# The masks of two score blocks issued together in a first attention

## Chip, cores and metric

The kernel runs on one core of one Trainium2 chip. The metric is the device time of one execution in microseconds. The kernel before took 2025.93 us, the median of 3 runs (2025.61 to 2030.34).

The core has five engines, each with its own instruction queue: TensorE (PE in the profile; its weight loads are shown apart as PEld), VectorE (DVE), ScalarE (ACT), GpSimd (POOL) and SyncE (SP, here only for DMA). They meet through semaphores: an instruction can wait for a count that another engine's instruction raises. TensorE's results go to PSUM, eight banks of 512 f32 columns on each of 128 partitions.

## Reference

The input x has 8 sequences of 512 tokens with 128 channels. Four layers follow, each as `x = x + layernorm(f(layernorm(x)))`:

- a first attention with 16 heads of 64 over 4 key/value heads, rotary positions and a causal mask;
- a mixture of 8 experts (two chosen per token) beside a shared one, with hidden width 512;
- a second attention with 16 heads of 8, without a mask;
- a mixture of 4 experts, two chosen per token.

The part that the change touches:

```
att = jnp.einsum('bhtd,bhsd->bhts', q, k) / math.sqrt(D)
mask = jnp.tril(jnp.ones((T, T), dtype=bool))
att = jnp.where(mask, att, -jnp.inf)
att = jax.nn.softmax(att, axis=-1)
y = jnp.einsum('bhts,bhsd->bhtd', att, v)
```

## The kernel before

The four layers are called a, b, c and d. A sequence passes through them one after another, and the layers of different sequences run beside each other: the first attention of sequence i + 1 is interleaved with the experts of an earlier one (`phase_a`), the experts of layer b with the second attention (`phase_b`). The order on each engine is written out by hand in its own function, and semaphores tie the queues together. Nothing reorders the instructions later.

Inside a first attention, `a_scores(b, h)` on TensorE computes the scores of head h. The 512 query tokens are four blocks i = 0 to 3 of 128. By causality block i needs only its first 128 (i + 1) keys, so the score blocks are 128, 256, 384 and 512 columns wide. Each goes to its own PSUM bank, u % 4 with u = 4 h + i, by three matmuls that add up:

- the mask (L557): the last 128 columns get a bf16 identity times a bf16 triangle of large negative numbers, which starts the sum;
- the first product (L559): the queries `qs` as the stationary operand, `ks1` as the moving one, in f32r (a 4-byte format);
- the second product (L560): the same queries, `ks2` as the moving one. It raises `a_s`.

The queries and keys are split into a high and a low part that lie in different halves of the partitions, which is why there are two products. Since the bank of a block is the bank of the same block of the head before, the mask waits for that head's exponential (`a_exp`, L555).

The main loop, `a_main` on TensorE, runs over s = 1 to 18: the scores of head s, half of the value products of an earlier pair of heads (L583), and the ten transposes of the normalised probabilities of head s - 1 (L574), which wait for `a_pn`. The output projection (L593) comes in pieces at the end. Head 0's scores are issued before that, between pieces of expert work.

VectorE takes, for each s, the row maxima of blocks 0 and 1 (L1350, each waits for `a_s`), normalises head s - 1 (L1355, L1359, behind the exponentials of that head), then takes the maxima of blocks 2 and 3. On even s it copies a pair's values out (L1365). At s = 13 and 14 it also does the statistics and the scaling of the next layer's norm (L1285, L1289, L1308).

ScalarE computes the four exponentials of a head (L1070). Each also leaves its row sum through an accumulator read, which the profile shows as an instruction of its own (ACTIVATION_READ_ACCUMULATOR). It then copies the transposed probabilities out of PSUM (L1084, L1086), for the value products.

In the words below, a head's blocks are numbered 0 to 3 by their width, and "the third attention" is that of the third sequence.

Of the kernel before, what the change touches and what calls it, by code (L numbers as in the profile page):

```python
# [13 lines left out]
P = 128  # L14
NSEQ, T, C = 8, 512, 128
NB = T // P
# [9 lines left out]
UNITS = H0 * NB  # L26
# [8 lines left out]
HALVES = (slice(0, NB // 2), slice(NB // 2, NB))  # L35
# [65 lines left out]
def sandwich_kernel(nc, io):  # L101
    with ExitStack() as ctx:
# [9 lines left out]
        def sb(name, shape, dt=F32):  # L112
            t = nc.alloc_sbuf_tensor_at(name, shape, dt, offset=top[0])
            top[0] += size(shape, dt)
            return t
# [12 lines left out]
        def sem(name):  # L128
            return ctx.enter_context(nc.semaphore(name))

        ps = ctx.enter_context(nc.psum_tensor("ps", [P, 8, 512], F32))
# [7 lines left out]
        ident, identb, maskb = sb("ident", [P, P]), sb("identb", [P, P], BF16), sb("maskb", [P, P], BF16)  # L139
# [19 lines left out]
        qs = nc.alloc_sbuf_tensor_at("qs", [P, H0, T], F32R, offset=r_q[0])  # L159
# [4 lines left out]
        ks1 = nc.alloc_sbuf_tensor_at("ks1", [P, KV0, T], F32R, offset=r_k[0])  # L164
        ks2 = nc.alloc_sbuf_tensor_at("ks2", [P, KV0, T], F32R, offset=r_k[0] + 8192)
# [62 lines left out]
        a_s = sem("a_s"); a_nm = sem("a_nm"); a_exp = sem("a_exp")  # L228
# [263 lines left out]
        def _(pe):  # L492
# [47 lines left out]
            def a_scores(b, h):  # L540
                if h == 0:
                    pe.wait_ge(a_prod, 5 * b + 5)
                    pe.wait_ge(a_v, 2 * b + 2)
                    pe.wait_ge(a_kst0, 16 * KSTACK_DMAS * b + 16 * KSTACK_DMAS)
                if h == H0 // KV0:
                    pe.wait_ge(a_kst, 16 * KSTACK_DMAS * b + 16 * KSTACK_DMAS)
                if h % 4 == 0:
                    pe.wait_ge(a_qst[h // 4], 16 * QSTACK_DMAS * b + 16 * QSTACK_DMAS)
                for i in range(NB):
                    u = NB * h + i  # L550
                    n = P * (i + 1)
                    if u >= 4:
                        pe.wait_ge(a_exp, UNITS * b + u - 3)
                    q = qs[:, h, P * i:P * i + P]
                    s = ps[:, u % 4, 0:n]  # L555

                    pe.matmul(ps[:, u % 4, n - P:n], identb[:], maskb[:], start=True, stop=False,  # L557
                              skip_group_check=True)
                    pe.matmul(s, q, ks1[:, h // 4, 0:n], start=False, stop=False, skip_group_check=True)  # L559
                    pe.matmul(s, q, ks2[:, h // 4, 0:n], start=False, stop=True,  # L560
                              skip_group_check=True).then_inc(a_s, 1)

            def a_main(b, k=None, n=None):

# [34 lines left out]
                for s in range(1, H0 + 3):  # L599
                    if s < H0:  # L600
                        a_scores(b, s)
                    j = (s - 3) // 2
                    if s >= 3 and s % 2:
                        pe.wait_ge(a_pt, H0 * b + 2 * j + 1)
                        pe.wait_ge(a_pt_first, (H0 // 2) * b + j + 1)
                        if j > 0:
                            pe.wait_ge(a_yt, (H0 // 2) * b + j)
                        if j == 0 and k == "d":
                            pe.wait_ge(f_acc[k], E1 * n + E1 - 1)
                        weighted_values(j, (0, 3))  # L610
                    if s >= 3 and s % 2 == 0:
                        pe.wait_ge(a_pt, H0 * b + 2 * j + 2)
                        weighted_values(j, (1, 2)).then_inc(a_y_ps, 1)
                    if s == 1 and k == "b":
                        pe.wait_ge(f_acc[k], FFN[k]["n"] * n + FFN[k]["n"])
                    if s == H0:
                        if isinstance(b, int) and b == 0:
                            pe.wait_ge(s_wf, 16 * len(LATER))
                        pe.wait_ge(a_exp, UNITS * b + UNITS)
                        project(range(2))  # L620
                    if s <= H0:
                        transposes(s - 1)
                    if s == H0:
                        pe.wait_ge(a_yt, (H0 // 2) * b + H0 // 2 - 2)
                        project(range(2, H0 // 2 - 2))
                    if s == H0 + 1:
                        pe.wait_ge(a_yt, (H0 // 2) * b + H0 // 2 - 1)
# [179 lines left out]
            def phase_a(a, k, n):  # L807
# [33 lines left out]
                for what, e, m in pieces[NF:-NB]:  # L841
                    piece(k, n, what, e, m)
                a_scores(a, 0)
                for what, e, m in pieces[-NB:]:
                    piece(k, n, what, e, m)
# [173 lines left out]
            for p in range(1 + NG):  # L1019
                a_pair(0, p)  # L1020
            a_scores(0, 0)
            a_main(0)
            pe.wait_ge(res_done["a"], 1)
# [741 lines left out]
```

## Time and profile before

| | value |
|---|---|
| median of 3 runs | 2025.93 us |
| the profiled execution | 2028.65 us |
| its span | 2026.6 us |
| mean granted TensorE clock | 0.972 |
| TensorE (PE) busy | 1915.4 us, 95% of the span |
| weight loads (PEld) busy | 1199.8 us, 59% |
| VectorE (DVE) busy | 1295.9 us, 64% |
| ScalarE (ACT) busy | 1136.7 us, 56% |
| GpSimd (POOL) busy | 269.9 us, 13% |
| chain that ended last | PE 72%, DVE 16%, ACT 6%, issue 4% |
| of it, L559 and L560 | 3% each |

The profile is one execution of the program. The chain that ended last is followed back from the last instruction: at each step to what released it, or to the instruction before it on its engine. A step's time in the chain is what it adds, so it is shorter than the duration that the timeline records for the same instruction: matmuls overlap, and a recorded duration holds the way of the last column through the array too. "Issue" is time in which an engine waited for nothing that the profile shows.

### The profile page before, as it was taken

What the parts mean: (1) busy time and instruction counts of PE and PEld (TensorE: products, weight loads), DVE (VectorE), ACT (ScalarE), POOL (GpSimd) and SP (SyncE); (2) the same over time, 40 slices, a digit from 0 to 9 for tenths busy, and PEclk for the clock granted to TensorE, in tenths of its full rate; (3) what the DMA queues carried; (4) which work ended last, traced back from release to release, by engine and by line L of the source; (5) the groups of instructions that cost most, each with busy time, mean ns of one, the idle gap of its engine ahead of it and who ended that gap; (6) DMA issues with size and microseconds to landing.
All of it is one profiled execution on the core that took longest, in us unless ns stands there. A gap on an engine that the chain in (4) does not pass through costs nothing.

```text
span 2026.6 us, 32037 instructions
## 1 busy us (share of the span) xinstructions
PE 1915.4 (95%) x12232; PEld 1199.8 (59%) x12232; DVE 1295.9 (64%) x3123; ACT 1136.7 (56%) x2145; POOL 269.9 (13%) x401
## 2 busy tenths in 40 slices
PE   4999999999999999999999999999999999998997
PEld 2657666466664666636665477645666466663535
DVE  4872766388573885648765676647867388573633
ACT  2844653748537674466645576474753757437452
POOL 4030010040101301021010301004010030101001
PEclk7999999999999999999999999999999999999879
DMA  5716000053000610007000160004400052000000
GB/s 173 248 58 177 1 6 1 1 141 89 11 1 1 187 43 11 1 22 208 1 11 1 63 167 6 6 1 123 107 11 1 1 174 56 6 1 1 1 1 11
DMA packets 45938, 107.95 MB, mean 53 GB/s; under 512 B 7117, under 2 KB 8154, under 8 KB 45274
## 3 DMA queue, kind: packets, MB, share of 16 engines
q1 hardware_dynamic: 45114, 103.81, 18.0%
q8 instruction: 97, 1.59, 0.3%
q0 software_dynamic: 672, 2.10, 0.3%
q14 instruction: 55, 0.45, 0.1%
HBM read 61.85 MB, written 44.04 MB: 52 GB/s over the span
## 4 chain that ended last, share of the span: by engine, by line
PE 72%; DVE 16%; ACT 6%; issue 4%; POOL 1%; DMA 1%; SPq 0%; DVEq 0%; POOLq 0%; ACTq 0%
PE ps L764 17%; PE ps L756 16%; PE ps L574 6%; PE ps L583 6%; PE ps L559 3%; PE ps L724 3%; ACT pt L1110 3%; PE ps L593 3%; PE ps L560 3%; DVE pb L1359 2%; PE ps L681 2%; DVE nm L1350 2%; PE ps L705 2%; DVE acc L1513 1%; DVE prods L1336 1%
## 5 line engine op out<-in xcount | busy, mean ns | idle before, releaser
L1122 ACT ACTIVATE hid<-ps,f0b 128x512 f32<-128x512 f32 x288 | 196.5, 688 | 308.1 <-PE ps L756 288.4
L1070 ACT ACTIVATE pb<-ps,nm 128x128 f32<-128x128 f32 (+3 forms) x512 | 268.6, 532 | 134.9 <-DVE nm L1350 134.2
L1404 DVE TENSOR_REDUCE nm<-ps 128x4 f32<-128x2048 f32 x112 | 256.4, 2290 | 62.4 <-PE ps L681 62.4
L764 PEld LDWEIGHTS ps<-f0w,hid 128*128 128x128 f32 x2304 | 271.8, 192 | 41.3 <-issue 38.5
L764 PE MATMUL ps<-f0w,hid 128*128 128x128 f32 x2304 | 289.6, 279 | 0.0
L1350 DVE TENSOR_REDUCE nm<-ps 128x1 f32<-128x128 f32 (+3 forms) x512 | 232.8, 484 | 65.0 <-PE ps L560 58.8
L756 PE MATMUL ps<-xta,f0w 128*128 128x512 f32 x504 | 240.2, 608 | 2.2 <-ACT xta L1047 2.2
L378 POOL TENSOR_SCALAR rstd<-mv 128x2 f32<-128x2 f32 x128 | 28.0, 218 | 1573.5 <-DVE mv L1289 1571.0
L1110 ACT ACTIVATE pt<-ps 128x1024 f32<-128x1024 f32 x224 | 210.0, 1024 | 11.7 <-PE ps L709 11.2
L559 PE MATMUL ps<-ks,qs 128*128 128x128 f32 (+3 forms) x512 | 202.4, 397 | 0.0
L1513 DVE SCALAR_TENSOR_TENSOR acc<-ps,comb,acc 128x128 f32<-128x128 f32 x416 | 116.8, 343 | 125.0 <-PE ps L764 124.7
L574 PE MATMUL ps<-ident,pb 128*128 128x128 f32 x1280 | 168.5, 279 | 7.7 <-DVE pb L1359 7.7
L560 PE MATMUL ps<-ks,qs 128*128 128x128 f32 (+3 forms) x512 | 167.1, 326 | 0.0
L1359 DVE TENSOR_SCALAR pb<-pb,rsum 128x128 f32<-128x128 f32 (+3 forms) x512 | 163.1, 382 | 4.5
L574 PEld LDWEIGHTS ps<-ident,pb 128*128 128x128 f32 x1280 | 140.1, 142 | 41.5 <-DVE pb L1359 32.4
L583 PE MATMUL ps<-ptt,v 128*64 128x512 f32 (+3 forms) x1024 | 164.3, 444 | 0.0
L1122 ACT ACTIVATE hid<-ps,f1b 128x512 f32<-128x512 f32 x128 | 87.2, 687 | 116.5 <-PE ps L756 103.0
L756 PEld LDWEIGHTS ps<-xta,f0w 128*128 128x128 f32 x504 | 88.4, 191 | 92.1 <-issue 81.7
L724 PE MATMUL ps<-pt,vs 128*9 128x512 f32 x896 | 117.1, 595 | 15.7 <-ACT pt L1110 10.7
L557 PE MATMUL ps<-maskb,identb 128*128 128x128 bf16 x512 | 117.7, 230 | 14.8 <-DMA qs<-rotated 7.9
L764 PEld LDWEIGHTS ps<-f1w,hid 128*128 128x128 f32 x1024 | 119.0, 192 | 15.4 <-issue 8.8
L764 PE MATMUL ps<-f1w,hid 128*128 128x128 f32 x1024 | 122.5, 277 | 3.7 <-ACT hid L1122 2.8
(178 smaller groups left out, 2753.6 us busy)
## 6 DMA issues: line engine op xcount, KB each, us to landing
qs<-rotated SPq DMA_DIRECT2D x128, 256.0 KB, 5.0
rotated<-hi SPq DMA_DIRECT2D x40, 512.0 KB, 4.2
rotated<-lo SPq DMA_DIRECT2D x40, 512.0 KB, 4.1
ks<-rotated SPq DMA_DIRECT2D x64, 192.0 KB, 6.0
f0w<-f0w SPq DMA_DIRECT2D x2, 2304.0 KB
ks<-rotated SPq DMA_DIRECT2D x64, 64.0 KB, 2.0
x<-x SPq DMA_DIRECT2D x9, 256.0 KB, 2.6
f1w<-f1w SPq DMA_DIRECT2D x2, 1024.0 KB
```

Source lines behind the costliest of these rows:

```text
L559: pe.matmul(s, q, ks1[:, h // 4, 0:n], start=False, stop=False, skip_group_check=True)
L560: pe.matmul(s, q, ks2[:, h // 4, 0:n], start=False, stop=True, skip_group_check=True).then_inc(a_s, 1)
L574: last = pe.transpose(ps[:, bank, col:col + P], pb[:, h % 2, SEG[i] + P * kb:SEG[i] + P * kb + P], ident[:])
L583: last = pe.matmul(ps[64 * s:64 * s + 64, 7, P * kb:T], v0[:, kb, D0 * kv:D0 * kv + D0], ptt[:, (2 * j + s) % 3, TSEG[kb]:TSEG[kb] + n], s ...
L756: pe.matmul(ps[:, up_bank(k, b, u), :], g["w1"][:, e, m * P:m * P + P], xt_tile(k, b)[:], start=True, stop=True).then_inc(f_h[k], 1)
L764: last = pe.matmul(ps[:, y_bank(k, b, e), m * P:m * P + P], hid[e % 2][:, f, m * P:m * P + P], g["w2"][:, e, f, :], start=(f == 0), stop=( ...
L1070: act.activation(pb[:, h % 2, SEG[i]:SEG[i] + n], ps[:, u % 4, 0:n], ACT.Exp, bias=nm[:, u % 8:u % 8 + 1], accum_out=sums[:, h % 2, i:i + ...
L1110: act.activation(pt1[:, w % 4], ps[:, bank:bank + 2, :], ACT.Exp, scale=SC1).then_inc(c_exp, 1)
L1122: act.activation(hid[e % 2][:, m, :], ps[:, up_bank(k, b, u), :], ACT.Gelu_apprx_tanh if k == "b" else ACT.Gelu, bias=g["b1"][:, e, m:m + ...
L1350: dve.tensor_reduce(nm[:, u % 8:u % 8 + 1], ps[:, u % 4, 0:P * (u % NB + 1)], AX_X, ALU.max, negate=True).then_inc(a_nm, 1)
L1359: last = dve.tensor_scalar(seg, seg, rsum[:, h % 2, i:i + 1], None, ALU.mult)
L1404: dve.tensor_reduce(nm1[:, i, :, hq], ps[:, 0:GROUPS, :], AX_X, ALU.max, negate=True).then_inc(c_nm, 1)
```

## The change

The loop over the four blocks of a head becomes two halves of two blocks (`HALVES` holds the slices 0 to 1 and 2 to 3). In each half the masks of both blocks are issued first, then the two products of one block, then those of the other. The semaphores, their counts, the banks and the operands stay. Each mask keeps its own wait.

```diff
-                for i in range(NB):
-                    u = NB * h + i
-                    n = P * (i + 1)
-                    if u >= 4:
-                        pe.wait_ge(a_exp, UNITS * b + u - 3)
-                    q = qs[:, h, P * i:P * i + P]
-                    s = ps[:, u % 4, 0:n]
-
-                    pe.matmul(ps[:, u % 4, n - P:n], identb[:], maskb[:], start=True, stop=False,
-                              skip_group_check=True)
-                    pe.matmul(s, q, ks1[:, h // 4, 0:n], start=False, stop=False, skip_group_check=True)
-                    pe.matmul(s, q, ks2[:, h // 4, 0:n], start=False, stop=True,
-                              skip_group_check=True).then_inc(a_s, 1)
+                for half in HALVES:
+                    for i in range(NB)[half]:
+                        u = NB * h + i
+                        n = P * (i + 1)
+                        if u >= 4:
+                            pe.wait_ge(a_exp, UNITS * b + u - 3)
+                        pe.matmul(ps[:, u % 4, n - P:n], identb[:], maskb[:], start=True, stop=False,
+                                  skip_group_check=True)
+                    for i in range(NB)[half]:
+                        u = NB * h + i
+                        n = P * (i + 1)
+                        q = qs[:, h, P * i:P * i + P]
+                        s = ps[:, u % 4, 0:n]
+
+                        pe.matmul(s, q, ks1[:, h // 4, 0:n], start=False, stop=False, skip_group_check=True)
+                        pe.matmul(s, q, ks2[:, h // 4, 0:n], start=False, stop=True,
+                                  skip_group_check=True).then_inc(a_s, 1)
```

On TensorE one head of the main loop stands in the queue before as follows (`ks_95` and `ks_96` are `ks1` and `ks2`; the last number is the width):

```order
L557 MATMUL ps<-maskb,identb 128x128 [waits a_exp]
L559 MATMUL ps<-ks_95,qs 128x128
L560 MATMUL ps<-ks_96,qs 128x128
L557 MATMUL ps<-maskb,identb 128x128 [waits a_exp]
L559 MATMUL ps<-ks_95,qs 128x256
L560 MATMUL ps<-ks_96,qs 128x256
L557 MATMUL ps<-maskb,identb 128x128 [waits a_exp]
L559 MATMUL ps<-ks_95,qs 128x384
L560 MATMUL ps<-ks_96,qs 128x384
L557 MATMUL ps<-maskb,identb 128x128 [waits a_exp]
L559 MATMUL ps<-ks_95,qs 128x512
L560 MATMUL ps<-ks_96,qs 128x512
```

A mask stands ahead of every first product. The same head on TensorE in the changed kernel, where the mask is L555, the first product L563 and the second L564:

```order
L555 MATMUL ps<-maskb,identb 128x128 [waits a_exp] x2
L563 MATMUL ps<-ks_95,qs 128x128
L564 MATMUL ps<-ks_96,qs 128x128
L563 MATMUL ps<-ks_95,qs 128x256
L564 MATMUL ps<-ks_96,qs 128x256
L555 MATMUL ps<-maskb,identb 128x128 [waits a_exp] x2
L563 MATMUL ps<-ks_95,qs 128x384
L564 MATMUL ps<-ks_96,qs 128x384
L563 MATMUL ps<-ks_95,qs 128x512
L564 MATMUL ps<-ks_96,qs 128x512
```

The first products of blocks 1 and 3 now follow a second product, and the masks of these blocks follow a mask. On the other engines nothing moves.

## Rows read from the trace of the kernel before

**Rows 1.** Chain of waits, one head of the third attention; columns: start us, us, step

```profile
461.76 0.06 PE ps L557
461.82 0.12 PE ps L559
461.93 0.11 PE ps L560
462.04 0.07 PE ps L557
462.12 0.17 PE ps L559
462.29 0.12 PE ps L560
462.41 0.07 PE ps L557
462.48 0.23 PE ps L559
462.71 0.18 PE ps L560
462.88 0.07 PE ps L557
462.95 0.29 PE ps L559
463.24 0.24 PE ps L560
463.48 1.23 PE ps L583 x8
464.71 1.24 PE ps L574 x10
```

**Rows 2.** Busy time by stretch; columns: stretch, its length, five engines, granted clock, DMA share, GB/s

```profile
46.90:50.20 3.30, 3.28 (x13) 2.29 (x13) 2.42 (x8) 1.68 (x6) 0.00 (x0) 0.50 1.06 220
215.20:218.50 3.30, 3.30 (x13) 2.24 (x13) 2.89 (x10) 3.30 (x10) 0.00 (x0) 0.50 0.00 0
461.60:503.47 41.87, 41.87 (x303) 28.63 (x301) 34.23 (x95) 33.74 (x96) 0.00 (x0) 1.00 0.29 76
```

**Rows 3.** Chain of waits, the router's matmuls of 8 moving columns, third sequence

```profile
542.11 0.79 PE ps L783 x8
```

**Rows 4.** Chain of waits, head 1 of the first attention; last row from the timeline

```profile
46.41 0.47 ACT pb L1070 x2
...
46.92 0.29 PE ps L557
...
49.19 0.13 PE ps L557
49.32 0.53 PE ps L559
49.85 0.43 PE ps L560
...
47.12 0.20 ACT L1070 ACTIVATION_READ_ACCUMULATOR pb<-ps,nm 128x1 f32 x1
```

**Rows 5.** Groups by line and shape; columns: count, busy us, mean ns, idle before

```profile
L557 PEld LDWEIGHTS ps<-maskb,identb 128*128 128x128 bf16 x512 | 50.0, 98 | 47.6 <-issue 29.0 <-ACT pb L1070 11.5
L559 PEld LDWEIGHTS ps<-ks,qs 128*128 128x128 f32 x512 | 103.6, 202 | 1.4
```

**Rows 6.** Timeline, block 3's exponential and block 2's next mask, third attention

```profile
503.63 0.19 ACT L1070 ACTIVATION_READ_ACCUMULATOR pb<-ps,nm 128x1 f32 x1
...
504.12 0.23 PE L557 MATMUL ps<-maskb,identb 128*128 128x128 bf16 x1
```

**Rows 7.** Timeline (rows with a line's operation) and chain, both ends of the third attention

```profile
460.45 1.31 PE L574 MATMUL ps<-ident,pb 128*128 128x128 f32 x10 [0.77 <-DVE pb L1359]
...
500.63 0.29 PE ps L559
...
504.31 0.42 DVE nm L1350
...
515.22 1.31 PE L574 MATMUL ps<-ident,pb 128*128 128x128 f32 x10 [0.27 <-DVE pb L1359]
```

## Prediction

> **What bounds the kernel now.** I read the shares of busy time first, then the chain of waits through one first attention, then the timeline at its two ends. TensorE is busy nearly everywhere, so the question is in which stretches its own queue sets the end, and with what. In the middle of a first attention it does: the chain of one head lies wholly on TensorE, mask (L557), first product (L559), second product (L560), four times over [rows 1], and then the value products and transposes. It is busy for all 41.87 us of that stretch, at a granted clock of 1.00 (2.4 GHz) [rows 2].
>
> The reader should compare three kinds of step in [rows 1]. For the blocks of 256, 384 and 512 columns the second product adds 0.12, 0.18 and 0.24 us to the chain, the first 0.17, 0.23 and 0.29: 0.05 more each time for the same columns and the same stationary operand. The mask adds 0.07, and 0.06 behind the transposes. In the 128-column block both products add 0.11 to 0.12, though the steps of the wider blocks (0.06 for each further 128 columns) say that 128 columns alone are worth 0.06.
>
> One explanation fits all of these: the 128 x 128 f32 stationary operand takes about 0.11 us to load, this load begins when the matmul ahead begins to stream, and a matmul ahead that streams for only 0.05 to 0.06 us leaves 0.05 of it bare. Matmuls of only 8 moving columns with such an operand come at 0.79 / 8 = 0.10 us each [rows 3], so the load sets the pace without any long stream and without one result being added to another. A stretch at clock 0.50 (1.2 GHz) [rows 2] shows everything doubled: first product 0.53, second 0.43, mask 0.13 [rows 4]. The excess is 0.10, so the load follows the granted clock too.
>
> The Trainium skill (TensorE: Matmul & The Clock Gate, LDWEIGHTS) gives a load as columns over 1.2 GHz, 107 ns for 128 columns. At full clock the trace agrees (0.10 to 0.11). At half clock such a load would just fit under a mask that streams for 107 ns and the first product would carry no excess; the trace has 0.10 there, so the sum goes by the rows.
>
> **The change, part by part.** No matmul, weight load, wait or DMA is added or removed. What changes is who stands ahead of whom.
>
> - *First product of block 1.* It stood behind a mask of 128 columns; now it stands behind the second product of block 0, also 128 columns. The cover is as short as before, so it stays at 0.17: gain 0. The bounds: 0 by the steps of block 0 (0.11 behind a product of 128 columns), 0.05 if the excess were not the load but something that a mask leaves behind.
> - *First product of block 3.* It stood behind a mask; now it stands behind the 384-column second product of block 2, which lasts 0.18 and covers the 0.11 of the load. It should fall from 0.29 to 0.24: gain 0.05 per head.
> - *First products of blocks 0 and 2.* Still behind a mask: 0.
> - *The second mask of each pair.* It stood behind a product and now stands behind a mask. Such a pair is not in the trace. The nearest row is the mask of block 1, behind a product of only 128 columns: 0.07. I take 0.07 again, gain 0. Lower bound of its cost: 0.053, the stream of 128 columns as half of the 0.11 above, which would give back 0.017 twice a head. Upper bound: its recorded load of 98 ns [rows 5] fully bare ahead of that stream, 0.15, which would cost 0.08 twice a head.
> - *The waits.* The mask of block 1 now has to see the ScalarE exponential of the previous head's block 1 before block 0's products can go, and the mask of block 3 that of block 3 before block 2's. Behind them on the queue stand two products each, and VectorE's maxima wait for those. In a steady head the exponential of block 3, its accumulator read included, ends at 503.63 + 0.19 = 503.82; the mask of block 2 starts at 504.12 [rows 6], so the moved mask is due at 504.19. It has 0.37 us of slack, and block 1's has more. Hidden.
>
> How many heads lie on the chain? In the third attention the first head whose 0.29 stands on it is at 462.95 [rows 1] and the last at 500.63 [rows 7]. By [rows 1], a head is 12 TensorE steps of 1.73 us in all, plus 1.23 and 1.24 for the value products and transposes: 4.2 us. So (500.63 - 462.95) / 4.2 + 1 = 10 heads. Each of the eight attentions shows the same count.
>
> The others do not pay. Ahead of them, heads 0 to 2 wait on the chain exponential, normalise, transpose: the transposes at 460.45 start behind a TensorE idle of 0.77 that ends with VectorE's normalisation [rows 7]. That gap swallows both the gain of those heads and the delay that the new waits put into head 2. Behind them, from 504.31 VectorE alone carries the chain, since it also takes the next norm's work, and TensorE stands idle 0.27 before the transposes at 515.22 [rows 7]. Three more heads are lost there. What is left is 10 of 16 heads: 10 x 8 x 0.05 = 4.0 us. In the second attention head 0 lies on the chain as well (0.05): 4.05.
>
> *The price at two ramps.* In the first two attentions TensorE restarts at half clock behind a mask that had waited for ScalarE, at 46.92 and 215.20 [rows 2, 4], and its queue is the chain from there. In the first, the block 1 mask would be due one mask step later, at 46.92 + 0.13 = 47.05, but its exponential ends at 47.12 + 0.20 = 47.32 [rows 4]; I add 0.04 for the release, since the mask at 46.92 starts 0.04 behind the end of the 0.47 that released it (46.41 + 0.47) [rows 4]. That is 47.36, a delay of 0.31. Block 3's saving at half clock is 0.10. The net loss is 0.2 each, and with some hundredths for block 3's own wait 0.25: 0.5 for both.
>
> Sum: 4.05 - 0.5 = 3.5 us. The profiled execution took 2028.65 us with a span of 2026.6, so it would come to 2025.1. It lies 2.7 above the median of the runs, 2025.93, from which I subtract the same 3.5: **2022.4 us**, 0.17% faster. What a measurement of this kernel can tell from no change is about 0.3%, 6.1 us, so I call this no change.
>
> **Rivals.**
>
> - *Larger gain.* If the second mask of a pair falls to 0.053, 2 x 80 x 0.017 = 2.7 us more go: 2025.93 - 6.2 = 2019.7. If the excess comes from what a mask leaves behind and not from the load, block 1's first product gains too, 80 x 0.05 = 4.0 more: 2018.4. For the second speaks that the excess always follows a mask; against it, that the second product of block 0 follows no mask and still takes 0.11, and that the 8-column matmuls of [rows 3] take 0.10.
> - *Nothing gained.* The moved wait of block 3 binds, or VectorE's chain through the heads takes over as soon as TensorE gets quicker. VectorE is busy 34.23 of 41.87 us in that stretch [rows 2], 82%, so it has room for 0.05 in 4.2; the wait has 0.37. If one of them ate the gain, the ramps would remain: 2025.93 + 0.5 = 2026.4.
> - *Slower.* The bf16 load of a mask cannot hide behind another mask. All masks of the trace stand behind f32 work, so their 0.07 says nothing certain of a mask behind a mask. At its upper bound the pair costs 80 x 2 x 0.08 = 12.8 us more: 2025.93 - 3.5 + 12.8 = 2035.2. The change stops paying once a second mask costs more than 0.07 + 0.025 = 0.095. Against it speaks the mask of block 1, which follows a stream of the same 128 columns and still adds only 0.07.
> - The Trainium skill (TensorE: Matmul & The Clock Gate, Weight-path perf modes) says that a full load of 128 weights that are not FP32 is read about twice as fast. By it the bf16 load takes about 53 ns and fits under one mask, which is against this rival. The trace agrees in kind: 98 ns recorded against 202 for the f32 load [rows 5].
>
> **How the numbers follow.** The forecast (a few us of gain, under 6.1) has 0.56, the larger gain 0.22, nothing gained 0.12, slower 0.07. The remaining 0.03 is for a granted clock that falls or rises at another place; the half-clock stretches cost up to 0.1 us per step, so a moved one is worth a few us either way, and I split it evenly between same and slower. Faster by over 0.3% is then 0.22, within it 0.56 + 0.12 + 0.015, rounded to 0.69, slower 0.09. The range reaches down past both larger gains, to 2017.8, and up past the empty case with its spread of a microsecond or so, to 2027.8; the slower rival is left out. The forecast's own range is 2020 to 2024.
>
> **What would show it.** In the chain of waits of a steady head: the first product of block 3 at 0.24 while that of block 1 stays at 0.17; two masks in a row at 0.06 to 0.07 each; the head 0.05 shorter, 4.15 instead of 4.20; no idle at the mask of block 3 with ScalarE as releaser beyond the first heads. In the first attention, the transposes of head 0 about 0.2 later measured from the restart. The prediction is wrong if block 1's first product falls too, if the second mask leaves 0.07 by more than 0.02, or if the stretch from the transposes of head 1 to block 1 of head 13 shrinks by something other than 0.5 us.

## The result

The changed kernel took 2013.19 us, the median of 8 runs (2008.0 to 2018.44), against 2025.77 us for 8 runs of the kernel before (2018.51 to 2030.34). The ratio is 0.9942, with a 95% interval of 0.9918 to 0.9966: faster by 0.6%, 12.6 us in the medians. The prediction said 2022.4 with a range from 2017.8 and called it no change. It was wrong. The gain is more than three times what was forecast. Two executions are left out of every number below, one of six of the changed kernel in a later experiment (5407.58 us, with the matmuls of its experts at a mean of 1647 ns instead of 606, though the record shows a clock of 1.00) and one of the kernel before in the same job (10349.1 us), and what slowed them is not known.

The runs do not scatter evenly. They fall into groups by the mean granted TensorE clock: the changed kernel had four runs at 0.984 (2008.0 to 2009.1 us) and four at 0.975 to 0.976 (2017.3 to 2018.4). Its profiled execution is of the second group.

| | before | after |
|---|---|---|
| profiled execution | 2028.65 us | 2018.14 us |
| its span | 2026.6 us | 2016.1 us |
| its granted clock | 0.972 | 0.976 |
| TensorE busy | 1915.4 us | 1900.6 us |
| VectorE busy | 1295.9 us | 1296.3 us |
| ScalarE busy | 1136.7 us | 1136.3 us |

This is one head of the third attention in the chain of waits after the change (columns: start us, us, step; L555 is the mask, L563 the first product, L564 the second, L587 the value products, L578 the transposes), with the next head's first row. It answers to [rows 1].

```profile
461.07 0.11 PE ps L555 x2
461.18 0.12 PE ps L563
461.29 0.11 PE ps L564
461.40 0.17 PE ps L563
461.57 0.11 PE ps L564
461.69 0.13 PE ps L555 x2
461.81 0.23 PE ps L563
462.04 0.17 PE ps L564
462.21 0.23 PE ps L563
462.45 0.23 PE ps L564
462.68 1.23 PE ps L587 x8
463.90 1.25 PE ps L578 x10
465.15 0.11 PE ps L555 x2
```

The first product of block 3 fell from 0.29 to 0.23, that of block 1 stayed at 0.17, as forecast. But each pair of masks costs less than the two masks did apart: 0.11 where they were 0.06 + 0.07, 0.13 where they were 0.07 + 0.07. The head takes 4.08 to 4.10 us instead of 4.19.

The medians over 126 heads, from the modelled ends of the matmuls, give more digits: what a step adds, in ns.

| step | before | after |
|---|---|---|
| mask of block 1 | 71 | 56 |
| first product of block 1 | 174 | 169 |
| mask of block 3 | 71 | 56 |
| first product of block 3 | 287 | 233 |
| head, end of its first mask to end of its last product | 1660 | 1574 |

So a head gained 0.086 us, not 0.05: 0.054 from the load that is now covered, 0.030 from two masks behind a mask, and the rest from a few ns here and there, as in the first product of block 1.

**Where 10.5 us of the two spans went.** I set the starts of each head's transposes in the two traces against each other, attention by attention. All numbers are in us; a minus is time saved.

| stretch | each | sum over 8 |
|---|---|---|
| transposes of head 1 to those of head 12 | 46.05 to 45.13 (second attention 47.47 to 45.87) | -8.1 |
| transposes of head 12 to those of head 15 | +0.07 | +0.5 |
| transposes of head 0 to those of head 1 | +0.19 (first attention +0.02) | +1.4 |
| transposes of head 15 to head 0's of the next, or the end | three at -0.18, the others +0.9 to -1.4 | -3.9 |
| start to the first transposes | | -0.4 |

In an attention without a change of clock nearby that is -0.92 + 0.07 + 0.19 - 0.18 = -0.84, or 6.7 us for eight, before what the restarts of the first two attentions cost. The remaining 3.8 are the balance of that cost and of the stretches in which one trace has more time at half clock than the other: wherever the two have the same clock, the last kind of stretch is at -0.17 to -0.19. One such place, by stretch (columns: stretch, length, five engines, granted clock, DMA share, GB/s), first before:

```profile
293.00:300.00 7.00, 6.64 (x18) 3.66 (x17) 2.88 (x9) 3.44 (x4) 1.87 (x4) 0.51 0.13 37
```

and the same work after:

```profile
290.00:297.00 7.00, 5.71 (x29) 3.66 (x28) 3.46 (x11) 5.10 (x7) 0.99 (x3) 1.00 0.01 3
```

TensorE ran at 1.2 GHz before and at 2.4 after. In the chain of waits of the kernel before the four expert matmuls there read

```profile
298.12 2.72 PE ps L756 x4
```

and after the change

```profile
293.10 1.78 PE ps L760 x4
```

No head is involved there. The change moved nothing in that place but the time at which it comes.

### The profile page after: what moved, and what is told of

The parts are those of the page before. It is cut to its first block, busy times and chain, and to the rows that moved or that the text cites. A ratio compares the mean times of both kernels' runs of the same rounds, so it can differ in the third digit from the quotient of the medians.

```text
span 2016.1 us, 32037 instructions
## 1 busy us (share of the span) xinstructions
PE 1900.6 (94%) x12232; PEld 1207.0 (60%) x12232; DVE 1296.3 (64%) x3123; ACT 1136.3 (56%) x2145; POOL 269.6 (13%) x401
## 4 chain that ended last, share of the span: by engine, by line
PE 72%; DVE 16%; ACT 6%; issue 4%; POOL 1%; DMA 1%; DVEq 0%; POOLq 0%; ACTq 0%
PE ps L768 17%; PE ps L760 16%; PE ps L578 7%; PE ps L587 6%; PE ps L728 3%; PE ps L563 3%; ACT pt L1114 3%; PE ps L597 3%; PE ps L564 3%; DVE pb L1363 2%; PE ps L685 2%; DVE nm L1354 2%; PE ps L709 2%; DVE prods L1340 2%; DVE acc L1517 1%
## 5 line engine op out<-in xcount | busy, mean ns | idle before, releaser
L563 PE MATMUL ps<-ks,qs 128*128 128x128 f32 (+3 forms) x512 | 181.7, 368 | 0.0
L578 PE MATMUL ps<-ident,pb 128*128 128x128 f32 x1280 | 168.2, 279 | 6.7 <-DVE pb L1363 6.6
L564 PE MATMUL ps<-ks,qs 128*128 128x128 f32 (+3 forms) x512 | 166.4, 325 | 0.0
L578 PEld LDWEIGHTS ps<-ident,pb 128*128 128x128 f32 x1280 | 140.1, 142 | 40.5 <-DVE pb L1363 31.4
L587 PE MATMUL ps<-ptt,v 128*64 128x512 f32 (+3 forms) x1024 | 164.3, 444 | 0.0
L1421 DVE COPY zt<-ps 128x512 f32<-128x512 f32 x28 | 19.4, 692 | 165.8 <-PE ps L728 165.8
```

The lines of the kernel that those rows point to most:

```text
L578: last = pe.transpose(ps[:, bank, col:col + P], pb[:, h % 2, SEG[i] + P * kb:SEG[i] + P * kb + P], ident[:])
L587: last = pe.matmul(ps[64 * s:64 * s + 64, 7, P * kb:T], v0[:, kb, D0 * kv:D0 * kv + D0], ptt[:, (2 * j + s) % 3, TSEG[kb]:TSEG[kb] + n], s ...
```

## Experiments

### Only the masks of blocks 2 and 3 together

```diff
-                for half in HALVES:
+                for half in (slice(0, 1), slice(1, 2), slice(2, 4)):
```

> Only the masks of blocks 2 and 3 are issued together; blocks 0 and 1 stand as before. Theory A (the f32 load of the stationary operand is bare behind anything that streams only 128 columns, and a mask behind a mask costs 0.055 us where a mask behind a product costs 0.07): in a steady head the first product of block 3 falls from 0.287 to 0.233 us, the second mask from 0.071 to 0.056, so 0.07 per head; over the 11 heads from the transposes of head 1 to those of head 12, 46.05 us become 45.3, and the time falls by 80 x 0.07 = 5.6 us on the chain of runs at the same granted clock. Theory B (a product behind a mask pays for something the mask leaves behind): the same for this kernel. Theory C (nearly all of the measured 12 us is a matter of where TensorE falls to half clock, and the heads give nothing): the stretch of 11 heads stays near 46.05.

Measured: 2018.16 us (12 runs), ratio 0.9961 (0.9942 to 0.9979). The 11 heads take 45.20 us, as expected (45.3). The steps are 56 ns for the mask of block 3, 231 for its first product, and 71 and 172 in block 1 as before; the head is 1582 ns. At a granted clock of 0.974 its three runs lie at 2020.8 to 2021.6, the 13 of the kernel before in all jobs at 2025.4 to 2026.9: 4.8 less in the means. So most of what the heads gain is here, and theory C alone, that the heads give nothing, is out.

### Only the masks of blocks 0 and 1 together

```diff
-                for half in HALVES:
+                for half in (slice(0, 2), slice(2, 3), slice(3, 4)):
```

> Only the masks of blocks 0 and 1 are issued together; blocks 2 and 3 stand as before. Theory A: the first product of block 1 stands behind a product of 128 columns that is as short as the mask, so it stays at about 0.17 us; only the second mask falls, by 0.015, and in all a head is 0.02 shorter: 11 heads take 45.8 us instead of 46.05, and the time falls by 1.6 us less up to 0.5 for the two ramps, which five rounds can hardly tell from nothing. Theory B: the first product of block 1 falls to about 0.12, a head is 0.07 shorter, 11 heads take 45.3, the time falls by 5 us.

Measured: 2021.63 us (12 runs), ratio 0.9988 (0.9972 to 1.0005), no change that can be told. The 11 heads take 45.76 us, where theory A gave 45.8 and theory B 45.3. Its chain of waits, blocks 0 and 1:

```profile
464.85 0.11 PE ps L555 x2
464.96 0.11 PE ps L563
465.08 0.11 PE ps L564
465.19 0.17 PE ps L563
465.36 0.12 PE ps L564
```

The first product of block 1 no longer stands behind a mask and still takes 0.17. So the excess is not something that a mask leaves behind, which was the second reason that the prediction gave for a larger gain.

### Block 1's products ahead of block 0's

```diff
-                    for i in range(NB)[half]:
+                    for i in (range(NB)[half] if half.start else (1, 0)):
                         u = NB * h + i
                         n = P * (i + 1)
                         q = qs[:, h, P * i:P * i + P]
...
-                    dve.wait_ge(a_s, UNITS * b + u + 1)
+                    dve.wait_ge(a_s, UNITS * b + u + (2 if u % NB == 0 else 1))
```

> The changed kernel, with both products of block 1 issued ahead of both products of block 0 (VectorE waits for both before the maximum of block 0). Theory A: the first product of block 0 now stands behind a 256-column product, whose 0.107 us cover its load, and falls from 0.115 to about 0.07; the second product of block 0 stays at 0.11, that of block 1 at 0.12. The pair is 0.04 shorter, 11 heads take 44.65 us instead of 45.13, and the time is 3 us below the changed kernel's at the same granted clock. Theory B: the first product of block 1, behind the masks, keeps its excess and that of block 0 was due to its mask too: it falls by 0.05, which looks the same; but then the second product of block 0, behind a product, should fall to 0.07 as well. If something in adding to the same bank twice made 0.11, both stay.

Measured: 2017.47 us (12 runs), ratio 0.9949 (0.9929 to 0.9969). One head of its chain up to the value products:

```profile
464.79 0.11 PE ps L555 x2
464.90 0.17 PE ps L563
465.07 0.12 PE ps L564
465.19 0.07 PE ps L563
465.26 0.11 PE ps L564
465.37 0.17 PE ps L555 x2
465.54 0.23 PE ps L563
465.77 0.18 PE ps L564
465.94 0.24 PE ps L563
466.18 0.23 PE ps L564
```

The first product of block 0, now behind 256 streamed columns, takes 0.07 instead of 0.12 (61 ns against 115 in the medians). The second one, behind 128 columns, stays at 0.11 (113 ns). Both are what the uncovered load asks for, and the second is what theory B excluded. But only 0.33 us of the 0.5 over 11 heads arrived (44.80, not 44.65): the second pair of masks takes 0.17 in this head. In the timeline of another head the block 3 mask stands behind ScalarE's accumulator read:

```profile
481.33 0.19 ACT L1074 ACTIVATION_READ_ACCUMULATOR pb<-ps,nm 128x1 f32 x1
...
481.47 0.33 PE L555 MATMUL ps<-maskb,identb 128*128 128x128 bf16 x2
```

The exponential is done at 481.52, and the second of the two masks, which is recorded together with the first, had to wait for it: over 126 heads its median step is 95 ns instead of 56. This is the wait that the prediction weighed and found slack. From the end of the accumulator read to the start of block 3's mask it is 0.28 us in the changed kernel (the prediction had 0.37) and 0.06 in this one (medians of heads 4 to 11), so here the mask starts as soon as it is released. The shorter pair of blocks 0 and 1 is the smaller part of that. The edit also lets VectorE begin later, since block 0's scores are now ready behind block 1's: counted from the start of the head's first mask, its maximum of block 0 starts at 0.78 instead of 0.54, and block 3's accumulator read ends at 4.67 instead of 4.52.

### Every mask issued twice

```diff
+                    pe.matmul(ps[:, u % 4, n - P:n], identb[:], maskb[:], start=True, stop=False,
+                              skip_group_check=True)
                     pe.matmul(ps[:, u % 4, n - P:n], identb[:], maskb[:], start=True, stop=False,
                               skip_group_check=True)
```

> The kernel before with every mask issued twice in a row (the second starts the sum anew, so the result is the same). It measures a mask behind a mask by itself. Theory A: each extra mask costs 0.053 to 0.06 us, a head is 0.22 longer and 11 heads take 46.05 + 2.45 = 48.5 us. The rival of the prediction (a bf16 load cannot hide behind another mask): 0.15 each, 0.6 per head, 52.6 us. The value taken in the prediction, 0.07: 49.1 us.

Measured: 2042.36 us in the only run, and 48.41 us for the 11 heads, beside 48.5 expected for 0.056 each. Blocks 1 and 2 in its chain (L557 and L559 are the two masks):

```profile
464.06 0.07 PE ps L557
464.13 0.06 PE ps L559
464.19 0.17 PE ps L561
464.37 0.12 PE ps L562
464.49 0.07 PE ps L557
464.56 0.06 PE ps L559
```

A mask behind a product adds 0.07, a mask behind a mask 0.056, with or without a wait of its own (here the second has none, in the changed kernel it has one). The rival by which a bf16 load cannot hide behind another mask is out.

### The clock: the changed kernel again, twice

> The changed kernel once more, for more runs of it and of the kernel before on one chip, each with its granted clock. Theory A + C (the heads give 5 to 7 us at the same granted clock, and the rest of the measured gain comes with a last phase, from the first single scores of the last second attention on, that ran at full clock in part of the runs): the times fall again into groups by granted clock, near 2018 at 0.976 and near 2008.5 at 0.984, and at a common clock they lie 5 to 7 us below the kernel before. Theory A alone (the changed heads gave all of it, the groups are chance): the kernel before shows the group at 0.984 as well, in a like share.

> The changed kernel again, beside the two others on one chip. Groups near 2008.5 and 2018 as in the runs before; at the same granted clock 5 to 7 us below the kernel before.

Measured: the first job has five runs at 2006.9 to 2008.8 (four, clock 0.984 to 0.985) and 2019.1 (0.974), ratio 0.9927 (0.9902 to 0.9952). The second job had three at 2008.8 to 2009.1 (0.983 to 0.984), one at 2012.9 (0.980) and two at 2018.3 and 2018.5 (0.976), ratio 0.9923 (0.9905 to 0.9942). Of its 19 runs in all, 11 have a clock of 0.981 or above. Of the 68 runs of the kernel before in the jobs of these experiments, none has: its groups are at 0.971 to 0.974 (2025.4 to 2031.1 us) and at 0.978 to 0.980 (2017.1 to 2021.2). The rival that the groups are chance and alike in both kernels falls. The shares are not constants of a kernel, though: the kernel before has 20 of 57 runs in its faster group in the first two jobs and none of 11 in the third.

What differs between the groups of the changed kernel is mainly one phase near the end, where the last second attention runs with the single scores between its steps. In the profiled execution of the changed kernel that phase ran at half clock:

```profile
1912.00:1941.00 29.00, 27.61 (x126) 8.68 (x122) 15.53 (x27) 12.35 (x13) 0.00 (x0) 0.50 0.00 1
```

in the one of the last job (2009.12 us, clock 0.984) it did not:

```profile
1902.00:1938.00 36.00, 31.57 (x219) 11.11 (x217) 23.48 (x42) 22.30 (x24) 0.00 (x0) 0.95 0.00 1
```

From the start of the last transposes of the eighth attention to the end that is 288.1 us instead of 299.1. In each of the four profiled executions with a mean clock of 0.982 or above, of whatever kernel, this stretch takes 288.1 to 290.7 us. In the eight others, at 0.972 to 0.978, it takes 299.1 to 302.4, but for the kernel with every mask twice (295.6).

### More work ahead of that phase, in the kernel before

The attention heads are not touched. The first projection of the last phase is issued eight times instead of once, or four times.

```diff
-                c_project(c)
+                for _ in range(8):
+                    c_project(c)
```

> The kernel before with the first projection of the last phase issued eight times instead of once (same result, 7 x 0.43 = 3.0 us more work of TensorE on the chain, long after the last first attention; nothing in the heads is touched). Theory C (whether the last phase keeps full clock hangs on when it begins, which the change shifted): the time does not rise by 3.0 us but the share of runs at 0.980 or above changes clearly, most likely upward, and with it the median falls by some us below 2026 in spite of more work. Rival (the granted clock of the last phase is chance or follows the load alone): median up by 3.0 us, to 2029, groups unchanged.

> The same with four projections instead of one, 3 x 0.43 = 1.3 us more. Theory C: another distribution over the same groups than with seven more; which one I cannot say beforehand. Rival: median up by 1.3 us, to 2027.3, groups unchanged.

Measured with three more: 2019.6 us (12 runs), ratio 0.9978 (0.996 to 0.9995), beside 2027.0 for the 28 runs of the kernel before in that job. Work was added, 1.3 us of it, and the median fell by 7.4 us, the mean by 4.2 (2025.7 to 2021.5). Seven of 12 runs have a clock of 0.982 or above. The stretch of the phase in its profile, and the same stretch of the kernel before:

```profile
1912.00:1948.00 36.00, 31.56 (x216) 10.57 (x213) 23.40 (x42) 23.19 (x25) 0.00 (x0) 0.95 0.00 1
```

```profile
1912.00:1948.00 36.00, 33.65 (x148) 10.51 (x144) 20.46 (x36) 16.67 (x17) 0.00 (x0) 0.53 0.00 1
```

With seven more: 2030.94 us (12 runs), ratio 1.0016 (0.9998 to 1.0035). Five of 12 runs are at 0.982 or above, but the median rose by 3.9, near the 3.0 of the rival; I had expected it below 2026. The share changed as theory C says, the median did not. Its mean over the runs is 2027.9, 2.2 above that of the kernel before in that job.

So how often the last phase keeps full clock does hang on what goes before it, with a microsecond or so of other work as the dose. These two runs do not separate a later arrival from the added matmuls themselves; the changed kernel, whose share rose without any added work, speaks for the arrival. Which arrival is a good one I could not say beforehand, and it is not settled.

### More work in the changed kernel

> The changed kernel with seven more projections in the last phase, as in the run of the kernel before. Theory C: at the same granted clock 5.7 us below the kernel before with seven more, and, as both then enter the last phase alike, nearly the same share at high clock, so that the medians too differ by 5 to 7 us and no longer by 12. Rival: as the pair without the extra work, 12 us apart.

Measured: 2021.87 us (12 runs), ratio 0.9972 (0.9955 to 0.9989). With seven more projections both kernels have the same mean clock, 0.9782, and like shares at 0.981 or above (4 and 5 of 12). Their means are 2020.5 and 2027.9: 7.5 us apart when the clock is alike, with a standard error of 2 for 12 runs each. The medians are 9.1 apart, where 5 to 7 had been expected, because each falls on another group.

> The changed kernel with three more first projections in the last phase (1.3 us more work), the dose that took the kernel before from none of 57 runs at a granted clock of 0.981 or above to 7 of 12. Theory A + C: at the same granted clock it lies 5 to 7.5 us below the kernel before with three more; its share at 0.981 or above is like that one's or like the changed kernel's (8 of 13 so far), so its median is near 2010 to 2014. Rival (the extra work helped the kernel before by chance): median 1.3 us above the changed kernel's in the same job.

> Block 1's products ahead of block 0's, with the same three more projections: the candidate for the fastest version. Theory A + C: at the same granted clock 1.5 us below the changed kernel with three more; the median between 2008 and 2014, depending on the share at high clock.

Measured: the changed kernel with three more 2014.17 us (6 runs, 0.9938, 0.9916 to 0.996), three of 6 runs at 0.983 or above; the swapped one with three more 2016.27 us (5 runs, 0.9941, 0.9927 to 0.9954). Neither beats the changed kernel, 2011.01 us in the same job. The means with three more are 2015.8 and, for the kernel before in the earlier job, 2021.5: 5.7 apart. The candidate for the fastest version failed: the swap gains about a microsecond in the heads, and five or six runs over groups this wide do not let one see it. Nor do they show that the added work helps the changed kernel.

**All runs in one view.** A straight line through all runs with a clock, with one slope for all kernels (1.26 us for each 0.001 of mean clock, residual 0.9 us), gives the distance from the kernel before at the same clock (+- is about two standard errors):

| kernel | at equal clock, us | runs at 0.981 or above |
|---|---|---|
| before | 0 | 0 of 68 |
| blocks 0 and 1 only | -2.9 +- 0.5 | 1 of 12 |
| blocks 2 and 3 only | -5.6 +- 0.6 | 3 of 12 |
| changed kernel, first 8 runs | -5.6 +- 0.7 | 4 of 8 |
| changed kernel, 5 and 6 more | -5.6 +- 0.9, -5.4 +- 0.8 | 4 of 5, 3 of 6 |
| swapped | -7.1 +- 0.6 | 5 of 12 |
| changed kernel, 3 and 7 projections more | -3.4 +- 0.8, -0.5 +- 0.6 | 3 of 6, 4 of 12 |
| swapped, 3 more | -4.0 +- 0.8 | 2 of 5 |
| before, 3 and 7 more | +3.3 +- 0.6, +7.0 +- 0.6 | 7 of 12, 5 of 12 |

The last row is a warning: 1.3 and 3.0 us of work show as 3.3 and 7.0. So is the sum of the two halves of the change, 8.5, beside 5.6 for the whole. A lost microsecond of clock is not worth the same everywhere, so such a line is good to 2 to 4 us where the half-clock stretches lie in other phases. The traces, with 6.7, and the pair with seven more, with 7.5, are the better measures of the heads, and the traces the sharper of the two.

## Why the prediction was wrong, step by step

- **First product of block 3, 0.05 less behind 384 columns: right.** 0.054 in the traces, and with the blocks 2 and 3 alone.
- **First product of block 1, no gain behind 128 columns: right**, shown by the kernel with only blocks 0 and 1. The rule behind both, the uncovered f32 load, also foretold the 0.061 of the swapped order.
- **Second mask of a pair at 0.07, gain 0: this step failed.** It took 0.056, close to the lower bound of 0.053 that I had written down and given to a rival. The row I leaned on was that of a mask behind a product, the dearer of the two neighbourhoods. Two masks a head, 10 heads and 8 attentions at 0.015 are 2.4 us. The heads summed to 6.7 us in the traces instead of 4.0, and the difference is this and the rounding of 0.054 to 0.05. This step alone would have given about 2019.7, the value of that rival, and would have left the time inside the range.
- **Ten of 16 heads pay: right.** The stretch up to head 1's transposes grew by 0.19 and the one behind head 12 by 0.07: TensorE came sooner and waited for VectorE. In the chain after the change the transposes of head 1 start at 455.62, again behind a normalisation, and 3.75 us behind that head's first exponential (451.87) as before (456.70 to 460.45). The 0.18 by which the transposes of head 0 come sooner is what the next stretch loses again. Net, 0.84 is what 9.8 heads gain.
- **Two ramps at 0.25 each: right in size, but at another mask, so in part luck.** From the first exponential that releases a mask to the next transposes the first attention took 49.85 + 0.43 - 46.41 = 3.87 before [rows 4], and the chain of waits of the changed kernel gives 49.98 - 45.87 = 4.11:

```profile
45.87 2.18 ACT pb L1074 x8
48.05 0.05 issue
48.09 0.29 PE ps L555
48.38 0.43 PE ps L563
48.81 0.32 PE ps L564
49.13 0.43 PE ps L563
49.56 0.43 PE ps L564
49.98 1.44 PE ps L578 x10
```

- That 0.24 is the wait of a mask for ScalarE. But the prediction made it of block 1's mask (0.31 late, 0.10 won back) and gave block 3's some hundredths. In the chain, the mask behind the exponentials stands directly ahead of block 2's products, so it is block 3's:

```profile
47.84 0.19 ACT L1074 ACTIVATION_READ_ACCUMULATOR pb<-ps,nm 128x1 f32 x1
48.09 0.10 PEld L555 LDWEIGHTS ps<-maskb,identb 128*128 128x128 bf16 x1 [0.32 <-ACT pb L1074]
```

- The wait of block 1's mask does not stand in the chain. The second attention has 0.26, again at block 3's mask.
- **The clock at 0.03, "a few us either way", split evenly between same and slower: this step failed, and cost more than the first.** Of the 12.6 us between the medians, 5.6 to 7.5 are the heads and the rest, about half, came with a higher granted clock. This is what carried the time out of the range. The forecast gave it a chance of 0.03 and no term in the sum; the two groups of the changed kernel lie 9 us apart. The profile had it in view: 37 us near the end at 0.50, in a phase whose chain alternates between TensorE and VectorE. I treated the clock as a property of the two ramps and not as something that every change of timing can move.
- **The median as base: right, with luck.** 2025.93 of three runs became 2025.77 of eight, so the base did not make the miss. But with 68 runs the kernel before spans 2017.1 to 2031.1 in three groups, and its medians by job are 2026.1, 2027.0 and 2028.8. A median of few runs can lie some us off by which groups they fall in, and the range left no room for that.

## What to carry to other kernels

In this kernel an f32 stationary load of about 0.11 us was covered by whatever streamed ahead of it: count the places where a short stream stands ahead of a long load and order the matmuls so that there are few. Where a new neighbourhood of two instructions is not in the trace, do not take the dearer neighbour's price as the likeliest; issuing the instruction twice measures it in one run. On a kernel that falls into half clock at several places compare many runs by their granted clock before a gain of under 1% is put down to an edit, because 1.3 us of added work made this one 7 us faster in the median and 4 in the mean.

## What the runs showed of the hardware

- Matmuls of a 128-column bf16 mask come at 56 ns behind each other and at 71 to 74 ns behind an f32r product, at a clock of 1.00. Half clock has 106 and 132. What the 15 ns are is open: the wait is not it, since a second mask costs 56 with and without one, and the masks of head 0, which have none, cost 72 behind a product.
- A first product with 128 columns takes 115 ns behind 128 streamed columns and 61 behind 256.
- A phase of alternating TensorE and VectorE work had a granted clock of 0.50 in one execution of the changed kernel and 0.95 in another, 11 us apart, and 1.3 us of work about 50 us ahead of it changed how often the kernel before had a mean clock of 0.981 or above: 7 of 12 runs instead of none of 68. Why the kernel before never came out of it at full clock in 68 runs, I did not settle.
